# A graph layer whose finish starts inside the drain of the edge loop, and a maximum subtracted by TensorE

### What does this kernel compute?

```python
xn = _layernorm(x, ln1_g, ln1_b)                          # 6250 nodes x 256
q, k, v = (xn @ Wq + bq), (xn @ Wk + bk), (xn @ Wv + bv)  # 8 heads of 32
ep = edge_attr_64 @ We + be                               # 100000 edges, sorted by dst
scores = einsum('ehd,ehd->eh', q[dst], k[src] + ep[:, None, :]) * DH ** -0.5 * ew[:, None]
m = segment_max(scores, dst)
ex = exp(scores - m[dst])
att = segment_sum(ex / segment_sum(ex, dst)[dst] * v[src], dst)
x1 = x + alpha * (att @ Wo + bo)
y = x1 + beta * (gelu(_layernorm(x1, ln2_g, ln2_b) @ W1 + b1) @ W2 + b2)
out = _layernorm(x + y)                                   # no gain, no shift
```

### Which lines change?

1. `subtract_maximum` becomes `complete_maximum`: VectorE no longer writes scores minus maximum. TensorE multiplies the line of scores by the identity, and the maximum by an identity times -1, into the same PSUM bank; ScalarE takes the exponentials from there.
2. The gate between loop and finish is gone; waits on single semaphores stand in its place. The buffers of the start of the finish lie in ring slots 0 to 3, which are free once group 213 is summed; the loads of weights, bias rows and first inputs are issued then.
3. VectorE and TensorE do the first pieces of the finish between the turns of the drain (`open_finish`).
4. In the last step VectorE weighs all four slots of a group; before, ScalarE weighed two of them with 8 instructions each.
5. ScalarE's warm-up call of Gelu also stands in turn 222. The bias rows are scaled in place.

```diff
+EARLY = 4
...
             def weigh_slot(it, c, a):
 
-                if not live(it, c):
+                if not live(it, c) or in_last_step(it, c):
                     return
...
+                if number(it, c) == NG + 2:
+                    nc.scalar.activation(warm[:, :], ones[:, 0:1], ACT.Gelu)
 
             walk(act, group)
-            gate(act, 1)
-
+            act.wait_ge(s_y, NG * GROUP_ITEMS)
...
             def transpose_exponents(it, c):
 
                 need(pe, s_carry, step_of(it, c) + 1)
-                need(pe, s_below, step_of(it, c) + 1)
-                tr(bank(5, P), below, ident[:, :]).then_inc(s_ex_ps, 1)
+                mm(bank(5, P), line, ident[:, :], start=True, stop=False)
+                need(pe, s_max, step_of(it, c) + 1)
+                mm(bank(5, P), reach, negative, start=False, stop=True).then_inc(s_ex_ps, 1)
...
+            def open_finish(k):           # TensorE, at the end of turn 220 + k
+
+                if k == 1:
+                    pe.wait_ge(s_prod, NG)
+                    transpose_att(0)
+                if k == 2:
+                    pe.wait_ge(s_wo, 16)
+                    project_att(0)
+                if k == 3:
+                    transpose_att(1)
+                if k == 5:
+                    transpose_xn2(0)
...
+            pe.wait_ge(s_w, 32)
+            pe.wait_ge(s_added, NG)
+            pe.wait_ge(s_hot32, NG)
+            pe.wait_ge(s_acc, ITEMS)
             for p in range(0, PAIRS - 2):
                 pair(p)
...
-                need(dve, s_max, step_of(it, c) + 1)
-                need(dve, s_ex_ps, step_of(it, c))
-                v.tensor_tensor(below, line, reach, ALU.subtract).then_inc(s_below, 1)
...
-                v.tensor_tensor(values(c, 1, 2), values(c, 1, 2),
-                                terms(c)[:, 1::2, :].unsqueeze(3).to_broadcast([P, GROUP // 2, H, DH + 1]),
-                                ALU.mult).then_inc(s_wv, 1)
+                first, apart = (0, 1) if in_last_step(it, c) else (1, 2)
+                v.tensor_tensor(values(c, first, apart), values(c, first, apart),
+                                terms(c)[:, first::apart, :].unsqueeze(3)
+                                .to_broadcast([P, GROUP // apart, H, DH + 1]), ALU.mult).then_inc(s_wv, 1)
...
+            def open_finish(k):           # VectorE, at the end of turn 220 + k
+
+                if k == 0:
+                    dve.wait_ge(s_acc, ITEMS - GROUP_ITEMS * ADD_LAG + GROUP_ITEMS)
+                    attention(0)
+                if k == 1:
+                    place_att(0)
+                if k == 2:
+                    attention(1)
+                    dve.wait_ge(f_bias, 32)
+                    v.tensor_scalar(bo_row, bo_row, alpha, None, ALU.mult).then_inc(f_rows, 1)
+                    v.tensor_scalar(b2_row, b2_row, beta, None, ALU.mult).then_inc(f_rows, 1)
+                if k == 3:
+                    dve.wait_ge(f_rows, 2)
+                    residual(0)
+                if k == 4:
+                    normalise_x1(0)
+                    place_att(1)
+                if k == 6:
+                    place_xn2(0)
```

More of the change, by code:

```diff
@@ L140, in graph_layer @@
         reach, at = carve(r_tmp, at, (P,), fp32)
-        below, at = carve(r_tmp, at, (P,), fp32)
+        negative, at = carve(r_tmp, at, (P,), fp32)
         ex, at = carve(r_tmp, at, (ROUND, SLOTS, H), fp32)
@@ L154, in graph_layer @@
         w_2, at = carve(r_ring, at, (FC, D), fp32)
-        assert at <= 4 * GROUP * KV * 4
-        att, at = carve(r_ring, 4 * GROUP * KV * 4, (2, D), fp32)
+        att, at = carve(r_ring, at, (2, D), fp32)
         attT, at = carve(r_ring, at, (DC, 2 * P), fp32)
@@ L161, in graph_layer @@
         xn2T, at = carve(r_ring, at, (DC, 2 * P), fp32)
-        both_a, at = carve(r_ring, at, (2, D), fp32)
+        bo_row, at = carve(r_ring, at, (D,), fp32)
+        b2_row, at = carve(r_ring, at, (D,), fp32)
+        assert at <= EARLY * GROUP * KV * 4
+        both_a, at = carve(r_ring, EARLY * GROUP * KV * 4, (2, D), fp32)
         gelu, at = carve(r_ring, at, (FC, 2 * P), fp32)
@@ L167, in graph_layer @@
         y_out, at = carve(r_ring, at, (2, D), fp32)
[L168 to L171, removed]
         assert at <= RING * GROUP * KV * 4
@@ L233, in graph_layer @@
         s_x = [sem(f"x_loaded{i}") for i in range(5)]
+        s_wo = sem("projection_weights_loaded")
         s_w = sem("finish_weights_loaded")
-        gates = [sem(f"gate{i}") for i in range(2)]
+        s_gate = sem("prepared")
         s_step = sem("vector_step")
@@ L297, in graph_layer @@
         s_max = sem("maximum_complete")
-        s_below = sem("maximum_subtracted")
+        s_negative = sem("negative_identity_made")
         s_ex_ps = sem("exponents_transposed")
@@ L358, in hold, with gate, in_last_step @@
             eng.sem_inc(s_held, 1)
-        def gate(eng, i):
-            eng.drain().then_inc(gates[i], 1)
-            eng.wait_ge(gates[i], 5)
+        def gate(eng):
+            eng.drain().then_inc(s_gate, 1)
+            eng.wait_ge(s_gate, 5)
+        EARLY_ITEMS = (NG // RING * RING - RING + EARLY) * GROUP_ITEMS
+        assert NG % RING == 0 and ITEMS - 2 * GROUP_ITEMS * ADD_LAG >= ceil_div(n_edges, HALVES * P) + GROUP
+        def in_last_step(it, c):
+            return number(it, c) >= NG - GROUPS
         def load_items(engine, row, first, n, top):
@@ L475, in load_flags @@
             def load_flags(it, c):
-                hold(sp, (s_below, step_of(it, c) - ROUND + 1))
+                hold(sp, (s_max, step_of(it, c) - ROUND + 1))
                 sp.dma_start(flags[:, c // GROUPS % ROUND, :],
@@ L546, in _ @@
             sp.wait_ge(s_tables_out, 16 * (CCH + 2))
-            gate(sp, 0)
+            gate(sp)
             load_flags(0, 0)
             walk(sp, group, 2)
-            sp.wait_ge(s_y, (NG - 6) * GROUP_ITEMS)
-            sp.dma_start(w_o[:, :, :], A["Wo"].rearrange("(c p) n -> p c n", p=P)).then_inc(s_w, 16)
+            xt = A["x"].rearrange("(t p) d -> p t d", p=P)
+            ot = A["out"].rearrange("(t p) d -> p t d", p=P)
+            sp.wait_ge(s_y, EARLY_ITEMS)
+            sp.dma_start(w_o[:, :, :], A["Wo"].rearrange("(c p) n -> p c n", p=P)).then_inc(s_wo, 16)
+            sp.dma_start(bo_row[:, :], A["bo"].partition_broadcast(P)).then_inc(f_bias, 16)
+            sp.dma_start(b2_row[:, :], A["b2"].partition_broadcast(P)).then_inc(f_bias, 16)
+            sp.dma_start(x_in[:, :, :], xt[:, 0:2, :]).then_inc(f_x, 16)
             sp.dma_start(w_1[:, :, :], A["W1"].rearrange("(c p) n -> p c n", p=P)).then_inc(s_w, 16)
             sp.dma_start(w_2[:, :, :], A["W2"].rearrange("(c p) n -> p c n", p=P)).then_inc(s_w, 16)
[L554 to L560, removed]
             sp.wait_ge(f_both, 1)
@@ L643, in _ @@
             remainder2(NTILES - 1, 1)
-            gate(pool, 0)
+            gate(pool)
             def group(it, c):
@@ L660, in _ @@
             walk(pool, group)
-            gate(pool, 1)
             def root1(p):
@@ L673, in residuals @@
                 pool.tensor_tensor(both[odd][:, :, :], both[odd][:, :, :],
-                                   b2_b.unsqueeze(1).to_broadcast([P, 2, D]), ALU.add).then_inc(f_both, 1)
+                                   b2_row.unsqueeze(1).to_broadcast([P, 2, D]), ALU.add).then_inc(f_both, 1)
             def root2(p):
@@ L687, in _ @@
                 root1(p)
+                if p == 0:
+                    pool.wait_ge(s_y, NG * GROUP_ITEMS)
                 residuals(p, p)
@@ L767, in _ @@
             part2(NTILES - 1, 1)
-            gate(act, 0)
+            gate(act)
             def weigh_slot(it, c, a):
-                if not live(it, c):
+                if not live(it, c) or in_last_step(it, c):
                     return
@@ L788, in place_line @@
             def place_line(it, c):
-                hold(act, (s_line_ps, step_of(it, c) + 1), (s_below, step_of(it, c)))
+                hold(act, (s_line_ps, step_of(it, c) + 1), (s_ex_ps, step_of(it, c)))
                 mv(line, bank(5, P)).then_inc(s_line, 1)
@@ L944, in _ @@
             project(NTILES - 1, 1)
-            gate(pe, 0)
+            gate(pe)
             blocks = {}
@@ L989, in sum_item @@
                 need(pe, s_wv, number(it, c) + 1)
-                need(pe, s_wa, (number(it, c) + 1) * WEIGHED_BY_SCALAR)
+                need(pe, s_wa, min(number(it, c) + 1, NG - GROUPS) * WEIGHED_BY_SCALAR)
                 need(pe, s_acc, (number(it, c) - 1) * GROUP_ITEMS + i + 1)
@@ L1062, in group @@
                 sum_item(it, c - SUM_LAG, 1)
[L1064 to L1071, removed]
+                open_finish(number(it, c) - NG)
             def transpose_att(p):
@@ L1126, in pair @@
                 mlp(p)
[L1128 to L1132, removed]
+            def open_finish(k):
[9 more added lines that the diff above has]
+                    transpose_xn2(0)
```

(34 more changed lines are left out.)

### What does the profiler show before the change?

One profiled execution on the slowest core, in us unless ns is written; L12 is line 12 of the kernel. 1 busy time (PEld: TensorE's weight loads), 2 busy tenths in 40 slices (PEclk: granted clock), 3 DMA queues, 4 the chain that ended last, 5 costly groups with the idle time before them and its releaser, 6 DMA issues. The chain is left out here.

```text
span 1961.2 us, 38350 instructions
## 1 busy us (share of the span) xinstructions
PE 1681.5 (86%) x9470; PEld 1269.0 (65%) x9470; DVE 1678.9 (86%) x3059; ACT 1192.9 (61%) x4658; POOL 1065.0 (54%) x1137
## 2 busy tenths in 40 slices
PE   6996788888888888888888888888886899999998
PEld 4554566666666666666666666666664788888886
DVE  6794899999999999999999999999994566666663
ACT  4662577777777777777777777777876122222221
POOL 4765766667666666666667666666650222222211
PEclk9997899999999999999999999999998899999999
DMA  6326888888777888887888877788861011110110
GB/s 208 112 92 201 241 234 243 234 224 238 228 231 230 229 234 235 233 235 227 230 230 244 232 231 231 224 233 230 236 198 59 22 33 33 33 31 24 33 33 27
DMA packets 192984, 341.12 MB, mean 174 GB/s; under 512 B 29480, under 2 KB 115254, under 8 KB 192774
## 3 DMA queue, kind: packets, MB, share of 16 engines
q0 software_dynamic: 70960, 235.73, 42.0%
q1 hardware_dynamic: 120277, 101.75, 16.8%
q10 hardware_dynamic: 1536, 1.21, 0.2%
HBM read 317.56 MB, written 21.02 MB: 173 GB/s over the span
## 5 line engine op out<-in xcount | busy, mean ns | idle before, releaser
L655 POOL DMA_INDIRECT sb_r_ring<-kv_table,sb_src_item x880 | 860.9, 978 | 426.5 <-issue 231.8
L701 ACT ACTIVATE sb_r_ring<-sb_r_ring,sb_r_tmp 128x33 f32<-128x33 f32 x3520 | 783.0, 310 | 6.2
L994 PE MATMUL ps<-sb_r_ring,sb_r_tmp 128*128 128x264 f32 x1760 | 506.2, 412 | 19.6 <-DVE sb_r_q L1428 15.1
L958 PE MATMUL ps<-sb_r_q,sb_r_tmp 128*128 x2640 | 359.9, 289 | 48.1 <-DVE sb_r_tmp L1323 42.0
L994 PEld LDWEIGHTS ps<-sb_r_ring,sb_r_tmp 128*128 128x128 f32 x1760 | 310.3, 196 | 62.5 <-issue 29.6
L958 PEld LDWEIGHTS ps<-sb_r_q,sb_r_tmp 128*128 128x128 bf16 x2640 | 259.9, 103 | 138.5 <-issue 82.1
L701 ACT ACTIVATE sb_r_tmp<-ps 1x256 f32<-1x256 f32 (+1 forms) x385 | 174.2, 452 | 241.6 <-PE ps L1002 115.9
L871 ACT ACTIVATE sb_r_ring<-ps,sb_cols 128x256 f32<-128x256 f32 x200 | 94.9, 474 | 343.2 <-PE ps L1104 343.2
L1331 DVE TENSOR_TENSOR sb_r_ring<-sb_r_ring,ps 128x1024 f32<-128x1024 f32 x220 | 267.3, 1215 | 17.2 <-DMA sb_r_ring<-kv_table,sb_src_item 17.2
L1341 DVE TENSOR_TENSOR sb_r_ring<-sb_r_ring,ps 128x1024 f32<-128x1024 f32 x220 | 266.6, 1212 | 0.0
L1349 DVE TENSOR_REDUCE sb_r_tmp<-sb_r_ring 128x32 f32<-128x1024 f32 x220 | 266.5, 1211 | 0.0
(11 more groups left out here) (143 smaller groups left out, 1758.1 us busy)
## 6 DMA issues: line engine op xcount, KB each, us to landing
sb_r_tmp<-rel_table SPq DMA_DIRECT2D x110, 256.0 KB, 5.1
sb_r_tmp<-in_ef SPq DMA_DIRECT2D x440, 64.0 KB
sb_r_ring<-kv_table,sb_src_item POOLq DMA_INDIRECT x880
kv_table<-sb_r_ring SPq DMA_DIRECT2D x50, 260.0 KB, 2.1
sb_r_tmp<-flag_table SPq DMA_DIRECT2D x55, 128.0 KB, 5.8
sb_r_ring<-in_x SPq DMA_DIRECT2D x5, 1280.0 KB, 9.6
sb_r_ring<-in_x SPq DMA_DIRECT2D x25, 256.0 KB, 2.9
out<-sb_r_ring SPq DMA_DIRECT2D x25, 256.0 KB, 2.2
```

Of the source, the lines that this page charges most:

```text
L655: pool.indirect_dma_start(out=ring[:, c % RING, a, :], out_offset=None, in_=kv_table, in_offset=bass.IndirectOffsetOnAxis(ap=src_item[:, j ...
L701: return nc.scalar.activation(out, in_, ACT.Copy, **kw)
L958: last = mm(queries_ps(c)[:, a, :], hotT[:, c % RING, a, :], part_of(blocks[c % 2 * GROUP_ITEMS + a // HALVES], part), start=(part == 0), ...
L994: last = mm(bank(6 + i, ROW), hot32[:, c % 2, a, :], ring[:, c % RING, a, D:KV], start=(half == 0), stop=(half == HALVES - 1))
```

### How fast was the old version?

| | before |
|---|---|
| median of 3 runs | 1963.7 us (1961.03 to 1963.79) |
| the profiled execution, its own time | 1962.83 us |
| its span | 1961.2 us |
| PE busy | 1681.5 us, 86% |
| PEld busy | 1269.0 us, 65% |
| DVE busy | 1678.9 us, 86% |
| ACT busy | 1192.9 us, 61% |
| POOL busy | 1065.0 us, 54% |

### Did it help?

Run time went down by 1.5%.

| | before | after |
|---|---|---|
| median | 1963.6 us (1961.03 to 1963.79, 4 runs) | 1934.2 us (1931.98 to 1936.18, 4 runs) |
| ratio | | 0.9848, 95% interval 0.9836 to 0.986 |
| the profiled execution, its own time | 1962.83 us | 1931.98 us |
| its span | 1961.2 us | 1929.9 us |
| DVE busy | 1678.9 us | 1660.6 us |

A forecast was written before the change was run, and what follows sets the result against it. The prediction took VectorE, executing its program in order, to bound the kernel while edges are processed. From 1963.7 us it took 15 us for the loop and 17 us for the earlier finish, giving 1932 us, range 1921 to 1945.

The forecast's parts named there:

- The loop: Edge loop: VectorE loses a 292 ns subtraction in each of 55 steps, 16.1 us, counted as 15 us.
- TensorE's slack: Edge loop: TensorE's 1.0 us idle per step before transposing the scores falls to some 0.4 us; late in a few steps.
- The drain: Between loop and finish: about 25 us from the last exponentials to the projection of pair 1, which starts 17 us earlier.
- the weighing moves to VectorE: Drain: VectorE weighs all slots of the last four groups, about 1.4 us each, 5.6 us.
- What follows is TensorE's and stays: Finish from the projection of pair 1 on: TensorE runs nearly unbroken, so its time does not change.
- the opening's gain: Start of the finish: the projection of pair 1 starts near 1511 on the old time axis, 17 us earlier.
- The strongest way to slower: Loop and drain: late TensorE delays VectorE, finish work holds back last sums; near 1970 us, slower by over 0.2%: 0.02.

### Why was the prediction right?

The forecast was 1932 us, from 1963.7 - 15 - 17; measured were 1934.2 us. Both gains came about by the mechanisms it names; that the sum lies within 2.2 us is in part luck, as two errors in the finish nearly cancelled.

**The main cause.** Two gains, one in the loop and one between loop and finish. VectorE's program sets the pace of the edge loop, and a subtraction of 292 ns per step left it: with this part alone the kernel took 1950.3 us against 1964.0 us. And the start of the finish was a stretch of 25.5 us between the last addition of the loop and TensorE's first hidden product, in which each engine waited for another; woven into the drain it left 2.7 us: with this part alone 1952.2 us against the same 1964.0 us. Alone the parts gave 13.6 and 11.8 us, 25.4 together; the 29.4 us of both at once lie within the noise of that, and the second of these kernels lost 2.6 us to a slow stretch of TensorE in the MLP. What the removed gate, the earlier loads and the weaving each gave of the 22.8 us was not measured apart.

**The loop: forecast 15 us, right.** The 54 steps between the first and the last combination of the carries (the first instruction of `complete_maximum`, once per step) went from 1273.1 to 1256.5 us, 16.6 us or 0.31 us per step; timed alone the part gave 13.6 us (0.9909 to 0.9942 of before), and the whole kernel with VectorE subtracting again took 14.1 us more. That it is VectorE's time and not the shorter chain to the exponentials was shown with the subtraction executed by VectorE once more for nothing: the 54 steps took 1272.9 us again. By the Trainium skill (VectorE: DVE Perf Modes, "The TRN2 errata — SBUF-src ops pay a fixed extra latency per instruction") an fp32 `tensor_tensor` add of N columns takes (N + 151)/0.96 ns, stated for N of 512 and 2048. For N = 128 that gives an estimate of 291 ns, over half of it fixed, and the trace's 292 ns agree.

**TensorE's slack: a step that missed, without effect on the sum.** The forecast let the idle time before the transposition of the scores shrink from 1.0 to 0.4 us per step and took 1 us off for steps in which TensorE would be late. It did not shrink: 39.5 us in 40 steps, against 40.2 before. The extra product was paid elsewhere. Between 400 and 1340 (before: 1350) us TensorE's products for this step took 23.1 us more (18.5 + 18.0 against 13.4), but its gathers of the queries took 15.1 us less (246.9 against 262.0, 276 ns each against 288) and its idle time ahead of them fell from 30.3 to 21.9 us, while that ahead of the sums rose from 9.5 to 15.3. TensorE was busy for 84% of the time in both, at a granted clock of 0.98 against 0.96, and VectorE showed no wait on TensorE in the loop. The gathers took 276 or 277 ns in every kernel with the second product, 287 or 288 in every one without; why was not found out. Slack read in front of one instruction is not all the slack an engine has.

**The drain: the length was right, the parts less so.** The forecast had about 25 us from the last exponentials to the projection of pair 1; it started 20.8 us after them (1493.0 after 1472.2). Put on the time axis of the kernel before, by the last combination of the carries (1469.5 against 1484.8), that is 1508.3 where 1511 was forecast and 1528.5 had been: 20.2 us earlier, not 17; the first product of `hidden` (the MLP's first layer) followed it after 1.8 us instead of 3.6, so that one came 22.0 us earlier. The term "the weighing moves to VectorE" is hardly a gain of its own here: with ScalarE weighing its half again, all else changed, the kernel took 1936.0 us, not clear of the noise, and the drain was 1.4 us longer. The same part alone in the kernel before was worth 5.3 us (1960.8 against 1966.1 us on the same chip). So its gain depends on what else fills the drain.

**"What follows is TensorE's and stays": the step that failed.** It holds for the 413.9 us between first and last MLP product (413.8 after), but not for its two ends. Ahead of them 2.8 us came back (8.5 to 11.3 us): the second load of inputs now waits for GpSimd's residuals, which wait for the last sums, and VectorE waited 4.2 us for the load. This was read in the chain and not tried. Behind them 3.3 us came back (6.7 to 10.0 us): without the gate GpSimd drains for the first time after its 880 gathers at the very end, 7.3 us; with a drain put behind the gathers it took 0.8 us, and the stretch 6.6 us; the timed runs of that kernel, 1934.1 us, do not show the gain clear of the noise. So the forecast took the opening's gain 5.0 us too small (17 instead of 22.0) and left out these 6.1 us, and the two errors nearly cancel: net the finish gave 476.4 - 460.4 = 16.0 us, from the last combination to the end. That is the luck in the sum.

**The strongest way to slower**, TensorE late in every step, did not come about: VectorE never waited for TensorE in the loop. But TensorE was slow for a while in the drain, as in the kernel before: the granted clock was 0.87 from the last combination to the first product of `hidden`, a mean over times at its two levels of 1.2 and 2.4 GHz, and 0.75 in the 47.3 us that this took before. By the Trainium skill (TensorE: Matmul & The Clock Gate, Part 1) the clock is gated down when the engine is idle and activity releases it; the trace agrees in that the clock was 0.67 in the old seam, where TensorE was busy for 10.32 of 25.5 us, and 1.00 in the 8.5 us behind it, where it was busy for 8.11 us. What the clock alone was worth was not measured.

### What carries over to other kernels?

On the engine that is busy all the time, count instructions: one of 292 ns per step was worth about its length, and an engine with idle time could take over its work with a longer instruction of its own. A gate between two stages can cost the whole run-up of the second one; begin its first pieces in the gaps of the first stage's drain, in memory that comes free early, and then look for what in the new order still waits for the last of the old (here one output tile in a late ring slot). When a barrier is removed, find out what it paid for in passing: a closing cost that was hidden there may turn up at the end of the program.

### What did the runs show of the hardware?

- GpSimd's drain costs 7.33 us when it is the first one after 880 indirect gathers, although the last of them had been issued over 450 us earlier (7329 ns in the changed kernel, and the same with the idle subtraction put in), and 0.79 us when another came before. Its record can begin while gathers are still being issued: with the drain added behind the gathers it lasted 12.6 us, from 1439.8, but the last gather started at 1444.2 and ended at 1445.7; at the gate of the kernel before it lasted 10.0 us, from 1455.9, and the last gather ended at 1458.9. So it ended 6.6 and 7.0 us behind the last gather. At the very end of the changed kernel it ended 6.6 us behind GpSimd's last instruction (1929.7 after 1923.1). The first two were hidden under other engines' work. What it does in this time was not found out.
- An instruction of VectorE that nothing reads and nobody waits for still took its 292 ns, and the 54 steps became 16.4 us longer with it, 0.30 us each.
- TensorE's first 32 MLP products took 9.62 us with the early finish alone, at a granted clock of 0.73, and 7.07 us in the changed kernel, at 1.00; TensorE had idled for 1.6 us just before in both.
